# Experts of a small language model: eleven tiles of hidden units in two runs a block, with twelve product buffers

**Profiler page.** The page is one execution under the profiler, slowest core; times in us unless marked ns, Lnnn a source line. Parts: engine busy times, 40 slices in busy tenths (PEclk is TensorE's granted clock), DMA queues, the critical chain, the costliest instruction groups (busy, mean ns, idle before and its releaser), DMA issues.

```text
span 555.8 us, 10844 instructions
## 1 busy us (share of the span) xinstructions
PE 502.4 (90%) x3608; PEld 224.0 (40%) x3608; DVE 389.9 (70%) x853; ACT 324.8 (58%) x755; POOL 252.0 (45%) x277
## 2 busy tenths in 40 slices
PE   0079899999988999999999989999999999999997
PEld 0055455555543343434343344333243443334333
DVE  6645688888879999898989988852306465665543
ACT  1136466665643576667667768778983555334441
POOL 6777777773011302043020110020209888777884
PEclk9999799999999999999999999999999999999999
DMA  2511123343224000002000000000000000000000
GB/s 57 125 20 19 46 52 98 89 111 103 59 66 121 11 2 2 1 2 66 1 3 0 1 3 2 1 1 1 1 2 0 11 0 12 9 11 9 1 9 20
DMA packets 18430, 15.98 MB, mean 29 GB/s; under 512 B 9800, under 2 KB 14664, under 8 KB 18376
## 3 DMA queue, kind: packets, MB, share of 16 engines
q1 hardware_dynamic: 14896, 13.05, 8.2%
q0 software_dynamic: 3072, 2.14, 2.4%
q10 hardware_dynamic: 408, 0.10, 0.1%
HBM read 11.77 MB, written 3.41 MB: 27 GB/s over the span
## 4 chain that ended last, share of the span: by engine, by line
PE 56%; DVE 18%; issue 10%; POOL 6%; DVEq 3%; DMA 2%; ACT 2%; SPq 2%; POOLq 0%; ACTq 0%
PE ps L1594 13%; PE ps L1475 8%; PE ps L1376 7%; PE ps L1460 7%; PE ps L1612 6%; DVE mxc L1022 5%; POOL emb L518 4%; DVE pexp L947 2%; PE ps L1273 2%; DVE ps L1026 2%; PE ps L1623 2%; POOL embw L513 1%; PE ps L1331 1%; PE ps L1322 1%; DMA qk_parts<-qkp 1%
## 5 line engine op out<-in xcount | busy, mean ns | idle before, releaser
L798 ACT ACTIVATE pexp<-ps 128x512 f32<-128x512 f32 (+3 forms) x320 | 153.7, 538 | 60.3 <-PE ps L1463 35.0
L1022 DVE TENSOR_REDUCE mxc<-ps 128x1 f32<-128x512 f32 (+3 forms) x225 | 140.9, 678 | 17.8 <-PE ps L1376 14.0
L1376 PE MATMUL ps<-Ks,Qs 96*128 96x512 bf16 (+3 forms) x320 | 101.6, 349 | 7.5 <-DVE mxc L1022 3.9
L1234 DVE TENSOR_TENSOR emb<-pexp,ps 128x512 f32<-128x512 f32 x88 | 60.3, 688 | 65.0 <-ACT pexp L814 63.8
L1460 PE MATMUL ps<-Qs,Ks 99*128 99x512 bf16 (+3 forms) x320 | 104.8, 349 | 1.0 <-issue 0.6
L814 ACT ACTIVATE pexp<-ps 128x512 f32<-128x512 f32 x88 | 52.5, 597 | 62.9 <-PE ps L1594 60.3
L1594 PE MATMUL ps<-products,w 64*128 64x512 f32 x352 | 83.3, 608 | 1.9 <-DVE emb L1234 1.9
L1475 PE MATMUL ps<-pexp,Vn 128*32 128x512 f32 (+3 forms) x640 | 75.0, 541 | 1.5 <-ACT hT L750 0.9
L518 POOL DMA_INDIRECT emb<-table,rows x64 | 64.6, 1010 | 20.0 <-issue 19.2
L1376 PEld LDWEIGHTS ps<-Ks,Qs 96*128 96x128 bf16 x320 | 29.7, 97 | 78.1 <-issue 58.0
L540 POOL TENSOR_SCALAR var<-var 128x4 f32<-128x4 f32 x8 | 1.6, 204 | 119.0 <-ACT squares L761 96.7
(11 more groups left out here) (214 smaller groups left out, 704.9 us busy)
## 6 DMA issues: line engine op xcount, KB each, us to landing
Qs<-qk_parts SPq DMA_DIRECT2D x48, 64.0 KB
qk_parts<-qkp SPq DMA_DIRECT2D x8, 288.0 KB
csb<-cos SPq DMA_DIRECT2D x8, 192.0 KB
csb<-sin SPq DMA_DIRECT2D x8, 192.0 KB
Ks<-qk_parts SPq DMA_DIRECT2D x48, 32.0 KB
emb<-table,rows POOLq DMA_INDIRECT x64
out<-fin SPq DMA_DIRECT2D x8, 128.0 KB, 2.0
w<-w SPq DMA_DIRECT2D x2, 352.0 KB, 4.5
```

The lines of the kernel that those rows point to most:

```text
L798: a.activation(pexp[:, g % 2, h, off:], score_bank(g, h)[:, off:], ACT.Exp, scale=float(HD) ** -0.5).then_inc(exp_ok, 1)
L1022: v.tensor_reduce(mxc[:, h:h + together, t, c], unit_bank(u)[:, 0:together * w].rearrange("p (h s) -> p h s", s=w), AX, ALU.max).then_inc( ...
L1234: v.tensor_tensor(hu[:, q % HU, :], sg[:, q % 2, :], bank[2 * (q % GATES) + 1], ALU.mult).then_inc(hu_ok, 1)
L1376: last_mm = mm(dst, Qs[0:KSC, BLOCKS[j], h + i, t * P:(t + 1) * P], Ks[0:KSC, batch_blocks(j) + c, (h + i) // 2, 0:w], start=True, stop=no ...
```

**Timings so far.**

| what | value |
|---|---|
| time, median of 3 runs | 555.96 us (555.66 to 556.01) |
| profiled execution, its own time | 557.6 us |
| its span | 555.8 us |
| mean granted TensorE clock | 0.993 |
| busy: TensorE, VectorE, ScalarE, GpSimd | 502.4, 389.9, 324.8, 252.0 us |
| first gates of the experts, last product of `finish` | 413.5 us, 552.9 us |
| GpSimd's product of a tile with its shares (line 615), mean of one | 1279 and 1295 ns |
| VectorE's product of a tile (line 1234), mean of one | 688 ns |
| ScalarE's silu of a tile (line 814), mean of one | 597 ns |

**Computes.**

```python
# token stage, N = 2 x 2048 tokens, 64 channels
h = sum over 2 hashes of hash_weights[x] * table[hash(x)]
# attention 1, 8 heads, causal, linear (no softmax)
r = layernorm(h); Omega = tril(r @ Q[head] @ r.T); h = h + sum over heads of Omega @ (r @ E[head].T)
# block 2
x = layernorm(h)
q, k, v = projections of rmsnorm(x) with rotary angles; 4 query heads, 2 key heads of 16
x = x + softmax(causal(q @ k.T / 4)) @ v @ wo.T
flat = rmsnorm(x)
weights = top 2 of softmax(flat @ router_w.T), renormalised        # 8 experts
for e in range(8):                                                 # 170 hidden units each
    hh = silu(flat @ w1[e].T) * (flat @ w3[e].T)
    out = out + weights[:, e:e+1] * (hh @ w2[e].T)
return h + x + out
```

**Patch.**

`RUNS` has two runs a block, of six tiles and of five, where it had three of four, four and three. `hh_tiles` grows from eight buffers to twelve, in memory that is no longer read by then. The work put beside tiles moves: to the ends of runs for `finish` and the last block's projections, and to one step a tile for the top two. `finish` turns the block with plain transposes of 128 by 128 instead of products with two stacked identities of 64 columns; the two halves of each transposed tile are then added by VectorE in two additions, where there was one. Ahead of the experts, the scaling of their weights stands in ScalarE's order before the first block instead of after it, `outputs` of the last block before `high` of the one before it, and TensorE waits for `on_ok` after the first score instead of before it.

```diff
--- before.py
+++ after.py
@@ -78,7 +78,6 @@
         ident = sb("ident", [P, P])
         identb = sb("identb", [P, P], BF16)
-        ident2 = sb("ident2", [P, C])
         keep_t_ge_u = sb("keep_t_ge_u", [P, P])
         h_all = sb("h_all", [P, NT, C])
         x_all = sb("x_all", [P, NT, C])
@@ -162,7 +161,8 @@
         sg = pexp[:, 0, 0:2, :]
         hu = emb[:, :, :, :, :].rearrange("p r t s c -> p r (t s c)")
         spent = Vn[:, :, :].rearrange("p n w -> p (n w)")
-        hh_tiles = [pexp[:, 1, s, :] for s in range(NH)] + [pexp[:, 0, s, :] for s in (2, 3)] + [spent[:, s * BLK:(s + 1) * BLK] for s in range(2)]
+        states_spent = S[:, :, :, :].rearrange("p r k c -> p (r k c)")
+        hh_tiles = [pexp[:, 1, s, :] for s in range(NH)] + [pexp[:, 0, s, :] for s in (2, 3)] + [spent[:, s * BLK:(s + 1) * BLK] for s in range(4)] + [states_spent[:, s * BLK:(s + 1) * BLK] for s in range(2)]
         HU, SLOTS = RING, len(hh_tiles)
         GATES = 3
         ids_in, consts_in = sem("ids_in"), sem("consts_in")
@@ -405,14 +405,14 @@
-        RUNS = [[n * NKT + j for j in run] for n in range(NBLK) for run in ((0, 1, 2, 3), (4, 5, 6, 7), (8, 9, 10))]
+        RUNS = [[n * NKT + j for j in run] for n in range(NBLK) for run in ((0, 1, 2, 3, 4, 5), (6, 7, 8, 9, 10))]
         for i in (BPS, BPS + 1):
             put("spread", i, pool=shares_known)
             g = free_step(shares_known + 3)
             put("turn", i, pe=g, act=g)
-        FINISH_AT = 7
+        FINISH_AT = 10
         TILE_EVENTS = {e: [[] for _ in range(NBLK * NKT)] for e in ("pe", "act", "dve", "pool")}
         def beside(name, i, **tiles):
@@ -420,19 +420,19 @@
                 TILE_EVENTS[engine][g].append((name, i))
         beside("norm", 7, pe=2, dve=2)
-        beside("y_turn", 7, pe=3, act=3)
-        beside("y_product", 7, pe=7)
-        beside("y_sum", 7, dve=7)
-        beside("root", 7, pool=7)
-        beside("x_norm", 7, dve=10)
-        beside("x_kept", 7, dve=14)
-        beside("x_turn", 7, pe=14, act=14)
-        beside("x_product", 7, pe=21, act=21)
-        beside("top_logits", 2, dve=25)
-        beside("top_exp", 2, act=29)
-        for name, q in zip(TOP_TWO, (32, 36, 43, 43, 47, 47, 54)):
+        beside("y_turn", 7, pe=5, act=5)
+        beside("y_product", 7, pe=10)
+        beside("y_sum", 7, dve=10)
+        beside("root", 7, pool=10)
+        beside("x_norm", 7, dve=13)
+        beside("x_kept", 7, dve=16)
+        beside("x_turn", 7, pe=16, act=16)
+        beside("x_product", 7, pe=27, act=27)
+        beside("top_logits", 2, dve=29)
+        beside("top_exp", 2, act=32)
+        for name, q in zip(TOP_TWO, (35, 38, 40, 45, 47, 49, 51)):
             beside(name, 2, dve=q)
-        for i, q, turned in ((6, 54, 58), (7, 62, 69)):
+        for i, q, turned in ((6, 55, 60), (7, 64, 71)):
             beside("spread", i, dve=q)
             beside("turn", i, pe=turned, act=turned)
         for n in range(1, NBLK):
@@ -709,6 +709,7 @@
             act.wait_ge(eps_ok, at(0))
             load_table(ACT.Sqrt)
             scale_attention()
+            scale_experts()
             embed_squares(0)
             root_embed(0)
             turned(0)
@@ -736,12 +737,10 @@
                 g_copy(n, 1)
                 if n + 1 < NBLK:
                     turned(n + 1)
-                if n == 0:
-                    scale_experts()
             load_table(ACT.Exp)
             row(0, 5)
+            outputs(NBLK - 1)
             high(NBLK - 2)
-            outputs(NBLK - 1)
             middle(NBLK - 2)
             def norm(i):
@@ -814,7 +813,7 @@
                 a.activation(sg[:, q % 2, :], bank[2 * (q % GATES)], ACT.Silu).then_inc(sg_ok, 1)
                 if q == 0:
                     norm(NBLK - 1)
-                if n and j == 3:
+                if n and j == 7:
                     finish_copy(n - 1)
                 events(TILE_EVENTS["act"][q])
             finish_copy(NBLK - 1)
@@ -882,7 +881,6 @@
             for e in range(NE):
                 v.memset(rank[:, e:e + 1], float(NE - e))
             dve.wait_ge(masks_ok, at(0))
-            v.tensor_tensor(ident2[:, :], ident[:, 0:C], ident[:, C:P], ALU.add)
             v.tensor_copy(identb[:, :], ident[:, :]).then_inc(consts_ok, 1)
             def center(dst, x, i):
@@ -1203,9 +1201,13 @@
             def finish(n):
                 dve.wait_ge(en_ps, at(n))
+                en = bank[7].rearrange("p (t s c) -> p t s c", t=TPB, s=2)
                 dve.wait_ge(xh_ok, at(n))
+                v.tensor_tensor(xc[:, :, :], h_all[:, tiles(n), :], en[:, :, 0, :], ALU.add)
+                dve.drain()
+
                 wait(dve, out_done, at(n, 0, 16))
-                v.tensor_tensor(fin[:, :, :], h_all[:, tiles(n), :], bank[7][:, 0:TPB * C].rearrange("p (t c) -> p t c", t=TPB), ALU.add).then_inc(fin_ok, 1)
+                v.tensor_tensor(fin[:, :, :], xc[:, :, :], en[:, :, 1, :], ALU.add).then_inc(fin_ok, 1)
                 dve.drain()
             does = {"finish": finish, "norm": norm, "y_sum": y_sum, "x_norm": x_norm, "x_kept": x_kept, "spread": spread_shares, "x_turned": x_turned, "turn": turn, "x_keep": x_keep,
@@ -1562,11 +1564,12 @@
             pe.wait_ge(rope_ok, at(NBLK - 2, 2, 2))
-            pe.wait_ge(on_ok, at(NBLK - 1))
             pe.wait_ge(v_ok, at(NBLK - 2))
             for g in range(len(STEPS)):
                 stand = parts_of(g)
                 score(g, 0)
+                if g == 0:
+                    pe.wait_ge(on_ok, at(NBLK - 1))
                 max_units(stand[0], stand[1])
                 score(g, 1)
                 max_units(stand[1], stand[2])
@@ -1620,7 +1623,7 @@
                 pe.wait_ge(eT_ok, at(n))
                 take(7)
                 for t in range(TPB):
-                    last = mm(bank[7][:, t * C:(t + 1) * C], yT[:, t * P:(t + 1) * P], ident2[:, :], start=True, stop=True)
+                    last = nc.tensor.transpose(bank[7][:, t * P:(t + 1) * P], yT[:, t * P:(t + 1) * P], ident[:, :])
                 last.then_inc(en_ps, 1)
                 reader[7] = (fin_ok, at(n))
```

**Outcome.** Faster: a run takes 1.2% less time than it did.

The changed kernel takes 550.22 us, the median of six runs (548.58 to 551.19), against 555.99 us for the kernel before in the same six rounds. The ratio is 0.9878, with a 95% interval from 0.9859 to 0.9897. By the interval that is 5.7 to 7.8 us (0.0103 and 0.0141 times 555.99); the two medians lie 5.8 us apart. The profiled execution took 548.58 us, and its span is 546.7 us. It happens to be the fastest of the six, while the profiled execution of before (557.6 us) was slower than its median, so the difference of the two spans (9.1 us) says more than the change brought. The traces have to be compared stage by stage.

What follows compares the result with a forecast made beforehand. From 413.5 us on, TensorE was taken to bound the kernel; savings of 3.2, 3.3, about 2 and 0.3 us sum to 8.8, less 1 gives 7.8 us: 548.2 us predicted, range 545.0 to 552.0.

Steps and rivals of the forecast that it cites:

- The turn in finish: On TensorE in finish, four transposes take 0.59 us against 1.04: about 0.5 us in each of seven blocks, 3.3 us saved.
- The runs: In the experts, one run of gates and one of downs fewer a block: 0.4 us times eight, 3.2 us saved.
- The waits: TensorE stalls in the experts, moved to run ends and spread out, should give back about 2 us.
- the turn of y: It waits 0.60 us for VectorE at the start; counted within the about 2 us of stalls given back.
- the steps of the top two: A gate waits 1.18 us behind two steps beside one tile; spreading them counts within the about 2 us.
- GpSimd in the runs of six: GpSimd needs about 1.28 us a tile against gates every 0.85; with steps inside runs of six, 1 us taken off.
- The order ahead of the experts: Reordering before the experts saves 0.3 us, since the attention behind it is busy on TensorE anyway.

**Why the prediction was right.**

The prediction said 548.2 us with a range from 545.0 to 552.0, and 550.22 us was measured, so the direction and the range held. The main cause is the one that it named: in the experts TensorE works almost without a break, and the change takes work from TensorE. From the first gates to the last addition the kernel before takes 139.9 us and the changed one 133.2, and TensorE's busy time in this stage fell from 136.3 to 129.5 us. That the total came so near is luck in part, as terms that were too large and too small stand against each other.

- **The turn in finish.** I forecast 3.3 us in seven blocks, from a row of 1.04 us for the old turn and one of 0.59 us for four transposes. Seven times the difference of these rows is 3.2 us, so the term was 0.1 too large. The turn now takes 0.59 us, which is 0.45 less. With this part of the change alone the stage fell to 136.8 us: 3.1 us, by seven blocks of 0.45, while the last one was given back by VectorE's second addition (0.42 us and the way to it), as forecast.
- **The runs.** I forecast 0.4 us a block for one run less, 3.2 us. The block's period fell by 0.34 us beyond the turn, 2.7 us in eight. Putting one run more into the kernel before, with neighbouring tiles kept together, lengthened its period from 16.31 to 16.63 us, 0.32 us. Of it about 0.21 lies with the gates (2.78 us for three against 0.86 each) and 0.15 with the downs (1.01 us for two against 0.86). The term was a little too large, since its row of one lone gate (1.13 us) is from behind a wait and lasts 0.07 us longer than a gate between other work (1.06 us). The Trainium skill, TensorEngine Tiling (Array Packing), Key Properties, says that changing the tiling mode drains TensorE; gates use halves of the rows and downs halves of the columns, and a price of 0.32 us for each passage there and back agrees with it.
- **The waits: the term that missed most.** I expected the turn of y and the steps of the top two, moved and spread out, to give back about 2 us. The first came back whole, 0.6 us. The second did not: TensorE waited 1.9 us for VectorE's products before and 2.0 us after. I had read those waits as the doubling of two steps beside one tile. The rows point to another cost, the length of a step's instructions while GpSimd works. In the timeline of the kernel after, an addition of 128 x 8 numbers takes as long as a whole product of GpSimd (the second of the two at 482.55), and ends with it. A reduction, which has one input, takes 0.22 us beside such a product:

```profile
479.04 2.50 POOL L615 TENSOR_TENSOR S<-emb,share 128x512 f32<-128x512 f32 x2
480.45 0.22 DVE L1167 TENSOR_REDUCE cols<-tk 128x8 f32<-128x64 f32 x1
...
482.55 2.49 POOL L615 TENSOR_TENSOR pexp<-emb,share 128x512 f32<-128x512 f32 x2 [1.02 <-DVE emb L1236]
...
483.83 1.24 DVE L1191 TENSOR_TENSOR cols<-cols 128x8 f32<-128x8 f32 x1
```

  The same lines in earlier groups of blocks, in the attention. At 323.29 us GpSimd is idle; at 391.60 it works on four numbers a partition only:

```profile
323.29 0.17 DVE L1191 TENSOR_TENSOR cols<-cols 128x16 f32<-128x16 f32 x1
...
390.86 0.22 DVE L1167 TENSOR_REDUCE cols<-tk 128x8 f32<-128x64 f32 x1
390.99 1.02 POOL L542 TENSOR_TENSOR var<-var,mhalf 128x4 f32<-128x4 f32 x1
...
391.60 0.16 DVE L1191 TENSOR_TENSOR cols<-cols 128x8 f32<-128x8 f32 x1
```

  The addition takes 1.24 us against 0.16, while the reduction takes 0.22 us in both. The Trainium skill, SBUF — State Buffer, Who interferes with whom, says that a VectorE instruction with two inputs in SBUF contends with a GpSimd instruction that reads SBUF, and that the order of issue decides which of the two is blocked. The rows beside the products of 128 x 512 agree: there VectorE's addition came later and ended with GpSimd's product. The steps have several such instructions, wherever they stand: with the steps moved to the ends of runs TensorE still waited 2.4 us for VectorE's products, and the stage was 1.7 us longer than with the change as it is (0.8 us of it a wait behind ScalarE's copy of shares, whose turn had moved too). That this is the cause of those waits is read from the rows and not shown, as no run took it away.
- **GpSimd in the runs of six.** I took off 1 us, for GpSimd at about 1.28 us a tile against gates every 0.85. Six gates take 5.38 us in the chain of waits of most blocks, so nothing holds them there. In one block without top two they took 5.73 us, 0.35 more, as the sixth gate came behind VectorE's product; no row names GpSimd as its cause. So this term was mostly not needed, and it happened to cover much of the gain that the waits did not bring.
- **The end of the kernel.** I had no term for it. In the kernel before, the down of the last tile but one starts at 549.61 us, when GpSimd has ended that tile's product at 549.55, and the six downs there take 3.33 us, where three pairs of neighbours need 2.73. With the runs of six and five the last ten downs take 4.44 us, the time of five pairs. That wait of 0.6 us went too.
- **The order ahead of the experts.** I counted 0.3 us. The two traces differ by 2.4 us at the first gates, but the runs do not put that down to the order. The kernel before with only finish changed, and so with the old order, had its first gates at 410.63 us. The changed kernel with the old order had them at 415.15 us, in an execution whose TensorE clock stood at 0.65 between 60 and 70 us and at 0.69 between 170 and 180. Its median was 551.10 us against 550.22 with the new order, within the spread of either, and its stage took 133.2 us too. So no run shows the 0.3 us.

The sum by what was measured: 3.1 us for the turn, 2.7 for the runs, 0.6 for the wait of y and 0.6 for the wait at the end make 7.0. Against it stand 0.35 us for the late sixth gate in one block, and about 0.15 in the block of the top two, where the time from turn to turn fell by 0.64 us (18.68 to 18.04) and not by the 0.79 of other blocks. That leaves 6.5 of the 6.7 us by which the stage fell. The ratio of the times, 0.9878, is 6.8 us. The forecast of 7.8 had 1.4 us too much for the waits, 0.5 for the runs and 0.3 for the order; the 1 us taken off for GpSimd and the wait at the end, which it did not have, made up for most of that.

**What to carry to other kernels.**

Where one engine is without a break, price a change by what it takes from that engine, piece by piece from the chain of waits, and test it by the length of the stage: here the traces of two kernels with the same stage agreed to 0.01 us in it, while the whole executions of one kernel spread over 2.6 us. When tiles are grouped into longer runs on TensorE, cut the runs where products that share a pass stay together. Before moving small VectorE work to where there seems to be room, look at how long it lasts beside GpSimd: an instruction of 0.16 us took 1.24 here.

**What the runs showed of the hardware that was not expected.**

- Two downs that write different halves of a bank's partitions cost TensorE no more than one. Three downs took 1.86 us and four 1.87. Runs that cut such pairs apart (3, 3, 3 and 2 tiles for 4, 4 and 3) made the kernel 2.8% slower, 573.73 us.
- TensorE's clock falls to its lower level for some microseconds ahead of the experts, at places and for lengths that differ from execution to execution: between 50 and 70 us in seven of the eight traces, between 80 and 100 in the eighth (0.88 and 0.61, the kernel with runs of 3, 3, 3 and 2), and between 160 and 180 in four. In the stretches of 10 us with a lower clock TensorE was busy for 7.7 to 10.0 us.
- An estimate of the clock lost is the sum, over stretches of 10 us from 20 to 410 us, of 10 us times one less the granted clock. It comes to 1.7 us in three traces, with first gates at 410.4, 410.6 and 411.1 us; to 3.4 us in two, with 411.7 and 413.5; and to 5.1, 6.8 and 8.6 us in one each, with 411.9, 414.8 and 415.2. So more lost clock goes with later gates, but it is not the whole of the difference. The time of a transfer ahead of the attention differs as well (3.83 us in the chain of the kernel before, 3.11 us in that of the kernel after).
